# Moving the issue of a stage's two store DMAs from SyncE to ScalarE in a two-layer graph network

### What does this kernel compute?

```python
h = relu(layernorm(x))
x = x + gat(h, edge_index, W, att_src, att_dst, bias)   # 4 heads, softmax over a node's edges and itself
h = relu(layernorm(x))
x = x + gru(h, edge_index, edge_type)                   # typed messages, summed at their target
# gru: gi = messages @ w_ih.T + b_ih;  gh = h @ w_hh.T + b_hh
#      r, z = sigmoid(i_r + h_r), sigmoid(i_z + h_z);  n = tanh(i_n + r * h_n)
#      out = (1 - z) * n + z * h
```

### What was edited?

ScalarE's block of the node stage issues the two stores, at the head of its step, with the same semaphores; the output's lag goes from 14 to 13. SyncE keeps the loads and the wait for all stores at the end. The increment of a semaphore (`pass_on`) that stood between wait and store is left out.

```diff
-                    def store_x1(c):
-                        sp.wait_ge(x1, c.n + 1)
-                        pass_on(sp, sp_passed)
-                        sp.dma_start(rows_of(x1_table, c), X1[c.slot(8)][:, :, :]).then_inc(x1_stored[c.slot(8)], 16)
-
-                    def store_out(c):
-                        sp.wait_ge(outsum, c.n + 1)
-                        pass_on(sp, sp_passed)
-                        sp.dma_start(rows_of(out, c), OUT[c.slot(4)][:, :, :]).then_inc(out_stored[c.slot(4)], 16)
-
-                    skewed(sp, NODE_CHUNKS, U, [(0, load), (6, store_x1), (14, store_out)])
+                    skewed(sp, NODE_CHUNKS, U, [(0, load)])
...
-                    skewed(act, NODE_CHUNKS, U, [(3, relu_0), (8, tanh), (5, norm_1), (2, norm_0), (7, sigmoids), (5, relu_1)])
+                    def store_x1(c):
+                        act.wait_ge(x1, c.n + 1)
+                        act.dma_start(rows_of(x1_table, c), X1[c.slot(8)][:, :, :]).then_inc(x1_stored[c.slot(8)], 16)
+
+                    def store_out(c):
+                        act.wait_ge(outsum, c.n + 1)
+                        act.dma_start(rows_of(out, c), OUT[c.slot(4)][:, :, :]).then_inc(out_stored[c.slot(4)], 16)
+
+                    skewed(act, NODE_CHUNKS, U, [(6, store_x1), (13, store_out), (3, relu_0), (8, tanh), (5, norm_1), (2, norm_0), (7, sigmoids), (5, relu_1)])
```

### Where does the old version spend its time?

The page is one execution under the profiler, slowest core; times in us unless marked ns, Lnnn a source line. Parts: engine busy times, 40 slices in busy tenths (PEclk is TensorE's granted clock), DMA queues, the critical chain, the costliest instruction groups (busy, mean ns, idle before and its releaser), DMA issues. The chain is left out here.

```text
span 3552.8 us, 41962 instructions
## 1 busy us (share of the span) xinstructions
PE 2495.3 (70%) x9075; PEld 1391.5 (39%) x9075; DVE 2406.1 (68%) x7273; ACT 1825.8 (51%) x4304; POOL 2740.1 (77%) x1773
## 2 busy tenths in 40 slices
PE   3999999999999963644444544454586666777776
PEld 2655555555555532322222322222243333333333
DVE  4998888888898963766555565557655555555554
ACT  2988888888888853543433444434322322322222
POOL 2766666666666668888888888887788888888888
PEclk9999999999999986666666666666798888888888
DMA  2333333333333332222222222222332333333331
GB/s 74 118 127 125 124 123 125 124 124 124 124 124 125 124 116 47 69 63 63 60 67 67 68 65 61 67 68 63 101 83 77 79 84 88 84 83 90 85 90 42
DMA packets 274004, 321.09 MB, mean 90 GB/s; under 512 B 70214, under 2 KB 184236, under 8 KB 273752
## 3 DMA queue, kind: packets, MB, share of 16 engines
q1 hardware_dynamic: 193752, 258.13, 22.6%
q0 software_dynamic: 80000, 60.28, 7.3%
HBM read 180.81 MB, written 141.30 MB: 91 GB/s over the span
## 5 line engine op out<-in xcount | busy, mean ns | idle before, releaser
L551 POOL TENSOR_TENSOR nRS<-nVE,minus_half 125x8 f32<-125x8 f32 x203 | 339.3, 1671 | 422.6 <-DVE nVE L608 385.1
L761 PE MATMUL bank<-nH1T,whh_T 128*128 128x500 f32 x1200 | 547.5, 592 | 8.7 <-ACT nZ L710 3.5
L843 POOL DMA_INDIRECT mXS<-x_table,mIX x200 | 362.9, 1814 | 79.3 <-issue 73.6
L866 POOL DMA_INDIRECT out<-mOUT,mIE x200 | 361.6, 1808 | 55.8 <-issue 55.2
L843 POOL DMA_INDIRECT gXS<-in_x,gIX x200 | 330.6, 1653 | 71.7 <-issue 59.7
L1255 PE MATMUL bank<-mHM,msgW_sb 128*128 128x500 f32 x800 | 345.1, 584 | 0.0
L843 POOL DMA_INDIRECT gXD<-in_x,gIX x200 | 289.7, 1449 | 61.0 <-issue 60.3
L675 ACT ACTIVATE nHN<-nX,nNB,nRS 125x128 f32<-125x128 f32 x800 | 326.7, 479 | 9.7 <-DVE nNB L619 9.7
L866 POOL DMA_INDIRECT x_table<-gOUT,gIE x200 | 278.4, 1392 | 66.4 <-issue 52.7
L1034 PE MATMUL bank<-gH,W_sb 128*128 128x500 f32 x100 | 98.3, 1085 | 288.0 <-DVE gQV L1116 288.0
L761 PEld LDWEIGHTS bank<-nH1T,whh_T 128*128 128x128 f32 x1200 | 212.4, 190 | 218.4 <-issue 216.8
(11 more groups left out here) (201 smaller groups left out, 6409.0 us busy)
## 6 DMA issues: line engine op xcount, KB each, us to landing
nX<-in_x SPq DMA_DIRECT2D x200, 250.0 KB
x_table<-nX SPq DMA_DIRECT2D x200, 250.0 KB
out<-nOUT SPq DMA_DIRECT2D x200, 250.0 KB
gKC<-e_keep_cut SPq DMA_DIRECT2D x50, 500.0 KB
mKC<-e_keep_cut SPq DMA_DIRECT2D x50, 500.0 KB
x_edges<-gOUT SPq DMA_DIRECT2D x50, 250.0 KB
mXD<-x_edges SPq DMA_DIRECT2D x50, 250.0 KB
mTYPE<-e_type SPq DMA_DIRECT2D x50, 250.0 KB, 5.5
```

The source lines that it names most:

```text
L551: pool.tensor_tensor(RS[b][:, :, :], VE[b][:, :, :], minus_half[0:ROWS, 0:2 * TILES].rearrange("p (k j) -> p k j", k=2), ALU.pow).then_inc ...
L761: i = pe.matmul(P[:, 0:CHUNK], whh_T[:, g, :], H1T[c.slot(4)][:, :], start=True, stop=True)
L843: pool.indirect_dma_start(out=rows_at(s, c, j), out_offset=None, in_=table, in_offset=bass.IndirectOffsetOnAxis(ap=s.IX[b][:, j:j + 1], ax ...
L866: pool.indirect_dma_start(out=to, out_offset=bass.IndirectOffsetOnAxis(ap=s.IE[b][:, j:j + 1], axis=0), in_=s.OUT[b][:, j, :], in_offset=None,
```

### How fast was the old version?

| what | value |
|---|---|
| time, median of 3 | 3546.99 us |
| profiled execution: its own time, span | 3554.55 us, 3552.8 us |
| busy, share of the span: PE, DVE, ACT, POOL | 70%, 68%, 51%, 77% |
| busy in 200 to 1200 us (node stage): PE, DVE, ACT, POOL | 933.74, 894.65, 840.31, 662.00 us |
| first and last load issue of the node stage | 47.67, 1250.84 us |
| SyncE's issue of the last nine output stores ends (1283.23 + 24.40) | 1307.63 us |
| DVE's wait for loads, 200 to 1200 us | 99.1 us in 158 waits |

### What was expected?

Transfers on five full DMA engines were taken to bound the node stage, with ScalarE's step nearly as long; 200 chunks x 0.06 us = 12 us lost gave 3560 us, with 8 chances in 10 between 3495 and 3650 us.

### Did it help?

The edit hardly moved the run time (+0.38%).

The changed kernel takes 3561.13 us (median of 5, 3556.49 to 3567.37), the kernel before in the same rounds 3548.28 us (3543.33 to 3552.12): a ratio of 1.0038, 95% interval 1.0024 to 1.0051. It is slower by about 13 us, and the forecast was 3560 us.

What follows compares the result with a forecast made beforehand.

Steps and rivals of the forecast that it cites:

- the five DMA engines: Node stage: each DMA of 125 large packets spreads over five engines, which are full at 124 GB/s, 5.2 engines' time.
- the fourth step: Node stage: a chunk goes from 6.25 to about 6.3 us, so 200 x 0.06 = 12 us are lost.
- The transfers want 6.2 us a chunk either way: Node stage: the change removes no bytes and spreads no block over more engines, so transfers still want about 6.2 us.
- DVE's wait for loads goes: Node stage: loads no longer queue behind stores, so DVE's 99 us of waiting in 1000 us should go.
- The wait for room moves to ScalarE: Node stage: SyncE's wait for queue room, 2.36 us in one store issue, passes to ScalarE with the stores.
- Two issues make ScalarE's step 5.75 to 6.2 us, a second bound beside the transfers: Node stage: issues of 0.25 to 0.47 us add to ScalarE's 5.25 us a chunk, before any wait for room.
- 200 steps x 0.06 us = 12 us lost: Node stage: a chunk goes from 6.25 to about 6.3 us, giving 3560 us.
- The other side, that two queues move more than 124 GB/s: Node stage: ScalarE's 5.97 us sets the step, 200 x 0.28 us gained, 3490 us; over 0.2% faster had chance 0.32.

### Why was the prediction right, and which step of it was not?

The main cause of the measured outcome, that the time hardly moved (3548.28 to 3561.13 us), is that the node stage is bound by the five DMA engines over which a transfer of 125 rows is spread, and that the change took no byte off them. The kernel before kept its queue's engines busy 32.6% of sixteen engines' time and moved 124.41 MB in 1000 us of the stage; the changed one 22.0 + 10.6 = 32.6%, and 123.78 MB. When the loads alone were begun as 120 and 5 rows, which spreads the larger part over fifteen engines, the stage moved 140 GB/s in place of 124 and the kernel before fell from 3547.33 to 3426.78 us, the changed one to 3431.33 us. The prediction read the five from the small packets, 2406 beside 60140 large ones, and the runs bear it out: with 125 rows a DMA has five small packets, five packets are under way for 75% of the time, and the first loads keep 0.33 of sixteen engines busy; with 120 rows it has fifteen, and those loads keep 0.97 busy. Which engines they were no run here shows. What makes the 13 us that are lost on top is known only in part, as the fourth step below says.

**The transfers want 6.2 us a chunk either way: right.** A step was 6.24 us and became 6.27 us (130 packets a DMA and three DMAs a chunk: 62546 packets in 1000 us before, 62244 after). The share of sixteen engines was 32.6% in both.

**DVE's wait for loads goes: right. The wait for room moves to ScalarE: half of it.** SyncE's long issues, 2.36 us in the rows, fit the reading that they waited for room: with split loads, where the transfers no longer set the step, its issue of the output took 0.40 us by the median and 0.80 at most, where it had taken 2.34 and 3.91. DVE's 99 us for loads in those 1000 us vanished. ScalarE then stood for 102 us at its stores, and DVE waited 100 us for output stores to land, which the prediction did not see: the output has four buffers. With the stores begun one or two places earlier in ScalarE's program that second wait went, ScalarE's became 170 us, and the kernel took 3566.95 us. The waits moved from engine to engine, and no time was gained.

**Two issues make ScalarE's step 5.75 to 6.2 us, a second bound beside the transfers: wrong.** This was the step that should have made the loss: it added the time of the issues, 0.25 to 0.47 us each, to the 5.25 us of the activations. With the loads split, where an issue of ScalarE took 0.75 us at most, the changed kernel was only 4.5 us slower than the kernel before, not 84 us, and its step was DVE's 5.54 us, the same in both. The issues, 0.26 and 0.36 us by their medians there, lie beside running activations in the trace and are not added to them. So no second bound of nearly the same size stood on ScalarE. Its standing still for want of room did not by itself cost time either: with all three transfers begun by ScalarE, it stood for 183 us of the 1000, and the kernel took 3552.88 us beside 3553.10 us of the kernel before.

**200 steps x 0.06 us = 12 us lost: the size was right by luck.** The step grew by 0.02 to 0.03 us, not by 0.06, and not by way of ScalarE. In the traces the stage ended 11.2 us later. About 5 us are the 0.63 MB that moved less between 200 and 1200 us, about 5 us the slower end (102 against 115 GB/s from 1250 to 1300 us), the rest the start. In those 1000 us the DMA engines did not want for work: five or more packets were under way 97 to 98% of the time before and after, and a large packet took 86.8 ns on average in place of 86.4. Why it took longer stays open. Two queues in place of one do not explain it alone: with the loads on ScalarE and the stores on SyncE, also two queues, the kernel lost only 0.08% (interval -0.01 to 0.17%), and with all three on ScalarE, one queue, 0.01% (-0.08 to 0.10%); in both of these ScalarE's other work also lags by four places more, so that the number of queues is not all that differs. Nor is it shown what part of the slower end is due to loads that run ahead: holding them back by two chunks raised the end to 110 GB/s, cost more at the start and in between, and the kernel took 3567.13 us.

**The other side, that two queues move more than 124 GB/s: it did not happen.** All four kernels with two queues and whole loads (the changed one, and those with the stores earlier, the loads held back, and the loads alone on ScalarE) moved less than the kernel before in the same 1000 us, 122.55 to 123.97 MB.

### What carries over to other kernels?

When an engine sits long in its DMA issues, look first at whether the DMA engines behind it are full, counted in the engines that the transfers really use: 32.6% of sixteen engines' time was here five or more packets under way for 97% of the time. There moving the issue elsewhere moved the wait: the kernels that only moved issues ended between 0.01% and 0.56% slower, while two DMAs of 120 and 5 rows in place of one of 125 were worth 120 us. A wait that goes from a row of the profile is not yet a gain: look for where it stands now.

### What did the runs show of the hardware that was not expected?

An issue on ScalarE of 0.26 us ran beside its activations. With the loads split, where none of its issues took over 0.75 us, two issues a chunk left the step at 5.54 us and the kernel 4.5 us longer, which is at most 0.02 us a chunk. With whole loads one took up to 2.78 us, and ScalarE stood for up to 3.0 us in front of the activation behind it.

At equal busy share the DMA engines did not always move the same number of packets: in 1000 us 62546 and 62991 with one queue (SyncE's, ScalarE's), and 61611, 61941, 62244 and 62337 with two, at 32.5 to 32.6% of sixteen engines. All four kernels with two queues lie on the lower side. This is one trace of each, and the two kernels with one queue differ by 0.7% between themselves, more than the nearest of the others lies below them, so that the number of queues is not shown to be the cause.
